# A fused state-space and feed-forward layer: operands laid out by the host, and the rows of B made in four column groups of the TensorE array

### Which function is being tuned?

```python
x = layernorm(x + mamba(x))
x = layernorm(x + ffn(x))

def mamba(x):                        # d_inner 512, 16 states
    xh, z = split(x @ W_in + b_in)
    xh = silu(depthwise_conv(xh, conv_w) + conv_b)
    B = xh @ W_x[:, 16:] + b_x[16:]  # 16 rows: "the rows of B"
    delta = softplus(xh @ W_dt + b_dt)
    h = exp(delta * -exp(A_log)) * h + delta * B * xh   # along the tokens
    return ((h.sum(states) + xh * D) * silu(z)) @ W_out + b_out

def ffn(x):                          # ternary weights, stored (out, in); hidden 1024
    h = silu(x @ w1_w.T * w1_s) * (x @ w2_w.T * w2_s)
    h = gelu(h @ h1_w.T * h1_s)
    h = gelu(h @ h2_w.T * h2_s)
    return h @ w3_w.T * w3_s
```

### What was edited?

The host hands over the tensors in other layouts: x also transposed (`x_t`), the feed-forward weights already turned into chunks, the vectors in one tensor, the weights of B padded from 16 to 32 columns. The transposes of x and of the weights, their copies and the comparisons are gone. xT is loaded by DMA. The weights are read once as integers, 22 pieces of 128x1024, whose bits are gathered by a bitwise "or" on VectorE for the flag, and they are copied within device memory (24 chunks). The rows of B are made by sixteen matmuls of 64 tokens instead of four of 256: each quarter of the tokens goes to its own 32 columns of the array and its own 32 PSUM partitions, and is stored by a DMA of its own. The tables place that work two steps later.

```diff
-    ("XT", 0): -32, ("Y01", 0): 30, ("Y23", 0): 36, ("FX", 0): 60, ("DT01", 0): -13, ("DT23", 0): 2, ("OUT", 0): 37,
-    ("PX0", 0): -28, ("PX1", 0): -28, ("BR", 0): -14, ("PZ0", 0): 4, ("PZ1", 0): -7, ("XT", 1): 4, ("Y01", 1): 54,
+    ("Y01", 0): 30, ("Y23", 0): 36, ("FX", 0): 60, ("DT01", 0): -13, ("DT23", 0): 2, ("OUT", 0): 37,
+    ("PX0", 0): -28, ("PX1", 0): -28, ("BR", 0): -12, ("PZ0", 0): 4, ("PZ1", 0): -7, ("Y01", 1): 54,
...
-    ("XT", 0): -31, ("XH", 0, 0): -27, ("YSUM", 0, 0): 20, ("Z", 0, 0): 9, ("SP_IN", 0, 0): -6,
+    ("XH", 0, 0): -27, ("YSUM", 0, 0): 20, ("Z", 0, 0): 9, ("SP_IN", 0, 0): -6,
     ("SP_OUT", 0, 0): -5, ("XH", 0, 1): -26, ("YSUM", 0, 1): 34, ("Z", 0, 1): -5, ("SP_IN", 0, 1): 3,
-    ("SP_OUT", 0, 1): 3, ("B", 0): -11, ("ROOT", 0): 40, ("NORM", 0): 58, ("FX", 0): 63, ("XT", 1): 8,
+    ("SP_OUT", 0, 1): 3, ("B", 0): -9, ("ROOT", 0): 40, ("NORM", 0): 58, ("FX", 0): 63,
...
-    ("STORE_B", 0): -10, ("LOAD_B", 0, 0): -6, ("LOAD_B", 0, 1): -4, ("LOAD_B", 0, 2): -2, ("LOAD_B", 0, 3): 0,
+    ("LOAD_XT", 0): -36, ("LOAD_XT", 1): 5, ("STORE_B", 0): -8, ("LOAD_B", 0, 0): -6, ("LOAD_B", 0, 1): -4, ("LOAD_B", 0, 2): -2,
+    ("LOAD_B", 0, 3): 0,
...
+CHECK_AT = (-29, -29, -25, -25, -25, -25, -24, -24, -24, -24, 6, 8, 10, 12, 14, 16, 18, 20, 22, 24, 26, 28)
+
+RELOAD_AT = (1, 3, 5, 7, 9, 11, 13, 15, 17, 19, 21, 23)
+
+
+LATE_AT = 8
+COPY_AT = tuple(24 + 11 * c // 6 for c in range(CHUNKS))
+RING_AT = 69
 COUNT_AT = (56, 57, 58)
...
+            def load_xT(e, b):
+                sp.dma_start(xT[:], ins["x_t"][b, bass.ds(e * P, P), :].rearrange("p (k t) -> p k t", k=KM)
+                             ).then_inc(xT_loaded, 16)
+
+            load_xT(0, 0)
+            sp.dma_start(w_in[:, :, 0:DI], ins["w_in"][:, :, 0:DI]).then_inc(w_x_in, 16)
+            sp.dma_start(vec[:], ins["vectors"]).then_inc(small_in, 16)
+            sp.dma_start(b_b[:], ins["b_b"]).then_inc(small_in, 16)
 
             def load_piece(i):
-                name, o, wide = pieces[i]
-                src = f_in[name][o * P:(o + wide) * P, :]
-                dst = stage[:, i % STAGES, 0:wide * src.shape[1]]
-                if wide > 1:
-                    dst, src = dst.rearrange("p (o k) -> p o k", o=wide), src.rearrange("(o p) k -> p o k", p=P)
+                dst = stage[:, i % STAGES, :].bitcast(F32)
+                if i < CHUNKS - 4:
+                    src = ins["w_ffn"][i]
+                else:
+                    k = 2 * (i - CHUNKS + 4)
+                    dst, src = dst.rearrange("p (c n) -> p c n", c=2), ins["w3"][k:k + 2].rearrange("c p n -> p c n")
                 sp.dma_start(dst, src).then_inc(staged[i % STAGES], 16)
 
...
+            def copy_chunk(c):
+                src = ins["w_ffn"][c] if c < CHUNKS - 4 else ins["w3"][c - CHUNKS + 4]
+                sp.dma_start(w_scratch[c][:, 0:chunk_width(c)], src).then_inc(w_copied, 16)
...
+                        e = due(p, t, SP_AT["LOAD_XT", b])
+                        if e is not None and not is_first(2 * e + b):
+                            e1, b1 = before(e, b)
+                            for key in (("PX1", b1), ("PZ0", b1), ("PZ1", b1)):
+                                wait_full(sp, e1, key)
+                                sp.sem_inc(sp_passed, 1)
+                            load_xT(e, b)
+                        e = due(p, t, SP_AT["STORE_B", b])
+                        if e is not None:
+                            n = 2 * e + b
+                            for q in range(NQ):
+                                wait(sp, b_loaded[q], 16 * n)
+                                sp.sem_inc(sp_passed, 1)
+                            wait_freed(sp, e, ("BR", b))
+                            for c in range(4):
+                                sp.dma_start(b_scratch[:, c * T // 4:(c + 1) * T // 4],
+                                             b_rows[2 * NS * c:2 * NS * c + NS, :]).then_inc(b_stored, 16)
+                            sp.wait_ge(b_stored, 64 * n + 64)
...
+                    for i in reload(p, t):
+                        sp.wait_ge(bits_put, i + 1)
+                        load_piece(i + STAGES)
+                    if isinstance(p, int):
+                        if PERIOD * p + t == LATE_AT:
+                            load_late()
+                        if PERIOD * p + t in COPY_AT:
+                            copy_chunk(COPY_AT.index(PERIOD * p + t))
+                        if PERIOD * p + t == RING_AT:
+                            sp.wait_ge(w_copied, 16 * CHUNKS)
+                            for c in range(SLOTS):
+                                load_chunk(c)
...
-            def turn_x(e, b):
-                src = wait_full(act, e, ("XT", b))
-                nc.scalar.copy(xT[:], pairs(src[:])).then_inc(freed[BANK["XT", b]], 1)
 
...
                 src = wait_full(act, e, ("BR", b))
-                wait(act, b_stored, 16 * (2 * e + b))
-                nc.scalar.activation(b_rows[:], src[:NS, 0:T], ACT.Identity, bias=b_b[:]
+                wait(act, b_stored, 64 * (2 * e + b))
+                nc.scalar.activation(b_rows[:], src[:, 0:T // 4], ACT.Identity, bias=b_b[:]
                                      ).then_inc(freed[BANK["BR", b]], 1)
 
...
-            def keep_turn(t):
-                src = wait_full_once(act, t + 1)
-                if t >= KEPT:
-                    act.wait_ge(kept_stored[t % KEPT], stored_count(t - KEPT))
-                nc.scalar.copy(kept[:, t % KEPT, :], src[:]).then_inc(rounded, 1)
...
-            def turn_weights(t):
-                i, k0 = turns[t]
-                pe.wait_ge(staged[i % STAGES], 16 * (i // STAGES + 1))
-                dst = claim_once(t + 1)
-                for j in range(4):
-                    mm = nc.tensor.transpose(dst[:, j * P:(j + 1) * P],
-                                             stage[:, i % STAGES, (k0 + j) * P:(k0 + j + 1) * P], ident[:])
-                mm.then_inc(full[ONCE[t + 1][1]], 1)
...
-                def turn_x(e, b):
-                    pe.wait_ge(x_loaded[b], 16 * e + 16)
-                    dst = claim(e, ("XT", b))
-                    for k in range(KM):
-                        for c in range(TB):
-                            mm = nc.tensor.transpose(dst[:, k * T + c * P:k * T + (c + 1) * P],
-                                                     x_tok[:, b, c, k * P:(k + 1) * P], ident[:])
-                    mm.then_inc(full[BANK["XT", b]], 1)
...
-                    wait_freed(pe, e, ("XT", b))
+                    pe.wait_ge(xT_loaded, 16 * (2 * e + b) + 16)
...
                     dst = claim(e, ("BR", b))
+
                     for k in range(G):
-                        mm = nc.tensor.matmul(dst[:NS, 0:T], w_b[:, k, :], u[:, b, k, :],
-                                              start=(k == 0), stop=(k == G - 1))
+                        for c in range(4):
+                            mm = nc.tensor.matmul(dst[2 * NS * c:2 * NS * (c + 1), 0:T // 4], w_b[:, k, :],
+                                                  u[:, b, k, c * T // 4:(c + 1) * T // 4],
+                                                  start=(k == 0), stop=(k == G - 1),
+                                                  tile_position=(0, 2 * NS * c), skip_group_check=True)
                     mm.then_inc(full[BANK["BR", b]], 1)
 
...
-            def compare_turn(t):
-                dve.wait_ge(rounded, t + 1)
-                if t >= 2:
-                    dve.wait_ge(freed[ONCE[t - 1][1]], uses_once(t - 1))
-                nc.vector.scalar_tensor_tensor(junk[:, t % 2, :], bank[ONCE[t + 1][1]][:], 0.0,
-                                               kept[:, t % KEPT, :].bitcast(F32), ALU.add, ALU.not_equal,
-                                               accum_out=differ[:, t:t + 1]).then_inc(freed[ONCE[t + 1][1]], 1)
+            nc.vector.memset(bits[:], 0).then_inc(bits_ready, 1)
+            dve.wait_ge(small_in, 32)
+
+            def put_bits(i):
+                dve.wait_ge(staged[i % STAGES], 16 * (i // STAGES + 1))
+                if i:
+                    dve.wait_ge(bits_put, i)
+                else:
+                    dve.wait_ge(bits_ready, 1)
+                nc.vector.tensor_tensor(bits[:], bits[:], stage[:, i % STAGES, :], ALU.bitwise_or).then_inc(bits_put, 1)
 
             def sum_different():
-                for k in (TURNS - 1, TURNS):
-                    dve.wait_ge(freed[ONCE[k][1]], uses_once(k))
-                nc.vector.reduce_sum(differ_all[:], differ[:], mybir.AxisListType.X).then_inc(counted, 1)
+
+                dve.wait_ge(bits_put, PIECES)
+                nc.vector.tensor_scalar(bits[:], bits[:], 0xFFF, None, ALU.bitwise_and).then_inc(masked, 1)
+                dve.wait_ge(masked, 1)
+                nc.vector.tensor_copy(dropped[:], bits[:]).then_inc(masked, 1)
+                dve.wait_ge(masked, 2)
+                nc.vector.reduce_sum(differ_all[:], dropped[:], mybir.AxisListType.X).then_inc(counted, 1)
```

(175 more changed lines are left out.)

121 lines of the change are left out of this document (19 added, 102 removed), and 9 rows, old and new, of tables (BANK, TURN_AT).

### Where does the old version spend its time?

The page is one execution under the profiler, slowest core; times in us unless marked ns, Lnnn a source line. Parts: engine busy times, 40 slices in busy tenths (PEclk is TensorE's granted clock), DMA queues, the critical chain, the costliest instruction groups (busy, mean ns, idle before and its releaser), DMA issues.

```text
span 2675.3 us, 49754 instructions
## 1 busy us (share of the span) xinstructions
PE 2518.2 (94%) x13747; PEld 2125.1 (79%) x13747; DVE 2199.0 (82%) x3804; ACT 2221.5 (83%) x4185; POOL 1988.4 (74%) x2185
## 2 busy tenths in 40 slices
PE   6778999999999999999999999999999999999986
PEld 5657888888878888888888888888888888887775
DVE  5999888897979889798897979889797988978631
ACT  5778889897988989898898989989898997989643
POOL 3667878778877877887787878878787887888632
PEclk8889999999999999999999999999999999999998
DMA  7542323333342333333233333323333333333232
GB/s 231 164 139 68 130 81 129 100 123 109 107 139 76 127 100 119 117 111 122 87 126 101 123 116 100 124 95 131 95 119 125 100 111 108 123 100 111 98 123 87
DMA packets 111130, 307.47 MB, mean 115 GB/s; under 512 B 12932, under 2 KB 34744, under 8 KB 110776
## 3 DMA queue, kind: packets, MB, share of 16 engines
q1 hardware_dynamic: 110776, 303.45, 34.3%
HBM read 274.57 MB, written 20.45 MB: 110 GB/s over the span
## 4 chain that ended last, share of the span: by engine, by line
PE 47%; DVE 20%; ACT 15%; issue 14%; POOL 3%; DVEq 1%; ACTq 0%; SPq 0%; POOLq 0%; DMA 0%
PE bank L1105 28%; DVE h L1371 10%; PE ysum L1138 7%; ACT decay L892 4%; PE bank L1092 3%; PE bank L1018 3%; PE bank L1069 2%; ACT L737 2%; DVE raw_a L1322 2%; PE bank L1044 2%; DVE bank L1255 1%; POOL drive L670 1%; PE bank L1030 1%; PE bank L1118 1%; DVE u L1255 1%
## 5 line engine op out<-in xcount | busy, mean ns | idle before, releaser
L1371 DVE TENSOR_TENSOR_SCAN h<-decay,state,drive 128x256 f32<-128x256 f32 x2048 | 1379.7, 731 | 185.0 <-ACT decay L892 143.9
L670 POOL TENSOR_TENSOR drive<-b_all,du 128x512 f32<-128x512 f32 x1024 | 1305.4, 1286 | 288.5 <-DVE h L1371 281.6
L892 ACT ACTIVATE decay<-delta,a_neg 128x256 f32<-128x256 f32 x2048 | 877.1, 468 | 114.2 <-DVE h L1371 81.4
L1138 PE MATMUL ysum<-ident,h 128*128 128x128 f32 x4096 | 528.4, 276 | 35.0 <-DVE h L1371 18.1
L1138 PEld LDWEIGHTS ysum<-ident,h 128*128 128x128 f32 x4096 | 476.7, 143 | 84.7 <-issue 23.4
L1105 PE MATMUL bank<-b_hi,ring 128*128 128x512 f32 x1024 | 414.5, 405 | 19.6 <-POOL b_lo L630 12.3
L630 POOL TENSOR_TENSOR a_lo<-raw_a,a_hi 128x1024 fp32r<-128x1024 f32 x128 | 305.4, 2387 | 162.8 <-ACT a_hi L858 146.0
L1105 PE MATMUL bank<-a_hi,ring 128*128 128x512 f32 x1024 | 408.0, 398 | 10.8 <-DVE u L1255 9.9
L1105 PE MATMUL bank<-b_lo,ring 128*128 128x512 f32 x1024 | 402.9, 393 | 0.0
L1105 PE MATMUL bank<-a_lo,ring 128*128 128x512 f32 x1024 | 400.7, 391 | 0.0
L1092 PE MATMUL bank<-fx,ring 128*128 128x512 f32 x1024 | 283.3, 412 | 15.9 <-DVEq L1312 6.2
(11 more groups left out here) (105 smaller groups left out, 3462.1 us busy)
## 6 DMA issues: line engine op xcount, KB each, us to landing
ring<-w_scratch SPq DMA_DIRECT2D x320, 512.0 KB, 3.3
b_all<-b_scratch SPq DMA_DIRECT2D x128, 512.0 KB, 5.3
ring<-w_scratch SPq DMA_DIRECT2D x64, 256.0 KB, 2.7
w_scratch<-kept SPq DMA_DIRECT2D x40, 256.0 KB, 4.5
x_tok<-in_L_attn_x SPq DMA_DIRECT2D x32, 256.0 KB, 4.7
stage<-in_L_ffn_h_w SPq DMA_DIRECT2D x16, 512.0 KB, 4.2
xr_old<-xr_new SPq DMA_DIRECT2D x16, 512.0 KB, 6.2
out<-xr_old SPq DMA_DIRECT2D x32, 256.0 KB, 2.3
```

Of the source, the lines that this page charges most:

```text
L670: nc.gpsimd.tensor_tensor(drive[:, j % PAIRS], b_all[:, st:st + 2, :], du[:, g:g + 1, :].broadcast_to([P, 2, T]), ALU.mult).then_inc(drive ...
L892: nc.scalar.activation(decay[decay_slot(t)][:, k], delta[:, g, :], ACT.Exp, scale=a_neg[:, g, st:st + 1]).then_inc(decay_done, 1)
L1138: mm = nc.tensor.matmul(ysum[:, g % 2, c, :], h[:, i % HS, k, c * P:(c + 1) * P], ident[:], start=(i % 8 == 0 and k == 0 and c == 0), stop ...
L1371: nc.vector.tensor_tensor_scan(h[:, i % HS, 2 * second + k, :], decay[decay_slot(t)][:, k], drive[:, j % PAIRS, k, :], state[:, b, g, st:s ...
```

### What were the times without the change?

| what | value |
|---|---|
| median of 3 runs | 2674.36 us (2671.99 to 2679.16) |
| profiled execution, its own time | 2677.14 us |
| its span | 2675.3 us |
| PE busy | 2518.2 us, 94% |
| DVE busy | 2199.0 us, 82% |
| ACT busy | 2221.5 us, 83% |
| POOL busy | 1988.4 us, 74% |
| DMA | 307.47 MB, mean 115 GB/s |

### What was predicted before the run?

TensorE was taken to set the pace from the second period on, VectorE in the first. The sum was 2674 - 17 (first period) - 16 (15 later periods) + 3 (before the scans) = 2644 us, range 2620 to 2668.

### Did it help?

Run time went up by 0.8%.

| | before | after |
|---|---|---|
| median | 2676.1 us (2671.99 to 2679.16, 5 runs) | 2698.06 us (2692.16 to 2701.88, 5 runs) |
| ratio after to before | | 1.008, 95% interval 1.0062 to 1.0097 |
| span of the profiled run | 2675.3 us | 2696.3 us |
| PE busy | 2518.2 us, 94% | 2464.3 us, 91% |
| DVE busy | 2199.0 us | 2210.2 us |

A forecast was written before the change was run, and what follows sets the result against it.

The forecast's parts named there:

- TensorE sets the pace; a period gains 1.2 us: Periods after the first: TensorE busy 157.5 of 160 us; removing two turns of x at 0.60 us gains 1.2 us each.
- The rows of B: take the middle, nought: Rows of B, each period: between 2.1 us more if matmuls follow each other and 1.2 us less if overlapping; taken as nought.
- one of two cases: Rows of B: the four column groups overlap, 0.25 to 0.5 us a batch, about 1.2 us less a period.
- The first period gains 17 us: First period, VectorE the limit: twelve bitwise passes, 14 us, replace 41 comparisons, 31 us, after the scans start.
- Before the scans 3 us are lost: Before the scans: VectorE takes in ten 0.5 MB pieces, rows of B wait for delta's first half; 3 us charged.
- The strongest way to slower: the small matmuls one after another, 2706 us: Rows of B: sixteen matmuls serial, weight loads exposed, 3.0 us a batch, 62 us over 15 periods; slower given 0.07.

### Why was the prediction wrong?

The prediction was 2644 us with a range of 2620 to 2668; the kernel took 2698.06 us, against 2676.1 before.

**The main cause of the outcome.** The change shifted TensorE's program so that the head of its loop over the periods came to lie 16 instructions ahead of the end of a block of 256 instructions. After each of eleven turns (jumps from the loop's end back to its head) TensorE ran seven transposes and stood 2.35 to 5.88 us for the next block, working on 1.3 to 1.6 us after that block had come in. Within this stop its clock fell from 2.4 to 1.2 GHz, for 6.8 to 10.2 us, of which it worked 2.8 to 5.5 us. With 32 idle instructions put ahead of the loop, and nothing else, the changed kernel took 2636.09 us, 62 us less than without them and 1.5% less than the kernel before (0.9852, 0.9835 to 0.9868). With 125 of them put into the kernel before, which moved its loop to the bad place, it took 2762.55 us, and had such a second stop and a fall of the clock at each turn, 256 instructions further from the program's start.

Over all eleven turns (620 to 2248 us) TensorE idled 77.8 us ahead of the transposes of the states, against 24.1 us with the 32 instructions (618 to 2184 us), and the products of delta were busy 170.7 us against 149.6, at the lower clock behind each stop; against that, 10.1 us of waiting for VectorE ahead of the products of the second hidden layer went away. Together that is 64.7 us (53.7 + 21.1 - 10.1), where the eleven periods differ by 64.5. So idle time is the larger part. How much the clock alone costs was not tried by a run of its own.

The Trainium skill, in "Runtime: NRT & Kernel Launch", section "Instruction fetch mechanics", says that instructions come in 16 KiB blocks of 256 and that a taken branch to a page that isn't held forces a fetch before execution goes on. By that rule a turn of a long loop stops the engine; the trace agrees, with 0.9 to 2.3 us at each turn of the kernel before. The second stop, when the block of the head is nearly used up, is what these runs add. Why the block behind it is asked for only 3.6 to 8.0 us after the first stays open.

**"TensorE sets the pace; a period gains 1.2 us".** That TensorE has little slack was right, but its work was not the whole of a period: 3.7 us of it were taken (two turns of x at 0.60 us, two batches of rows of B at 1.25 us) and, with the stop out of the way, the period went from 157.3 to 155.2 us. Part of the work taken came back as a wait of the products of delta for VectorE, 13.0 us over eleven periods against 0.4 before. No term stood for the place of the loop, and this is the step that failed: the periods of 160 us were taken as work alone, idle time at the turn of the loop (2.32 us, marked "issue", at one of them) was put at nothing, and so was any change of it. In place of a gain of 1.2 us, each of the eleven periods behind a turn took 3.8 us more.

**"The rows of B: take the middle, nought".** Mis-sized twice. Four matmuls were priced at 0.95 us a batch; they take 1.83, since each 32-bit matmul stands as two records (x8 for four). And the sixteen small ones overlap, which the prediction had as one of two cases: 0.58 us. With the column groups and their four stores taken back, and the loop in a good place, the period took 156.6 instead of 155.2 us. "TensorEngine Tiling (Array Packing)" of the Trainium skill, section "Key Properties", has different tiles load weights and multiply in parallel; the trace agrees, 32 records of 222 ns in 0.65 us.

**"The first period gains 17 us".** VectorE did set the pace there, but the size was wrong: the period gained 7.6 us. In that period ran 37 comparisons, not 41 (27.9 us); the twelve passes took 1385 ns each instead of 1150 (16.6 us); and the three passes over 1024 columns that make the flag, 4.5 us, were left out of the sum. VectorE's busy time, with overlaps counted once, fell by only 3.0 us (134.0 to 131.0); the other 4.6 us were idle time, which the prediction had at nearly none, and the comparisons had waited 4.8 us for ScalarE's rounding.

**"Before the scans 3 us are lost".** Wrong in sign: the first scan began at 35.4 instead of 42.2 us. The charge left out what was gained. The first input product began at 6.40 instead of 8.64 us, since xT is loaded and no longer made by transposes and a copy; and the rows of B, which took 3.59 us ahead of the first products of delta, now come behind them, so these began at 19.75 instead of 26.03 us. Of VectorE's ten passes eight were done by 29 us, ahead of a wait of 1.49 us for ScalarE, and cost nothing. The first two did cost something: VectorE's next work began behind them at 11.97 us, and its input had been ready since 11.09 us.

**"The strongest way to slower: the small matmuls one after another, 2706 us".** The time came close to that number for another reason; those matmuls were a gain.

**The sum.** With the 32 idle instructions the kernel took 2636.09 us, near the 2644 us predicted, but that is partly luck. In the trace of that run the stretch up to the first scan gained 6.9 us (3 lost in the prediction), the first period 7.7 (17 predicted), the fifteen others 30.1 (16 predicted), and the end behind the last scan 1.6.

### What carries over to other kernels?

When a kernel with a long loop changes its number of instructions, look at the turn of the loop in both traces before crediting or blaming the change: idle time marked "issue" in the middle of a group that waits for nothing, at every turn and always after the same instruction, is the sign, and one more packet on TensorE's instruction queue around the turn goes with it. It can be tried with a few dozen idle instructions ahead of the loop: 32 moved this kernel from 2698 to 2636 us. Few are better than many: behind 131 of them TensorE had idled 17.20 us, behind 32 of them 1.94 us. A change should be judged only with the head of the loop in an equally good place in both kernels, or the place of the code is measured and not the change.

### What did the runs show of the hardware that was not expected?

- One turn of TensorE's loop came with 0.9 to 3.2 us of idle time in all six kernels, and there was a second stop of 1.6 to 5.9 us in the two where 16 or 21 instructions were left in the block of the head. In the others 141 or more were left, by the same count.
- In the kernel before, idle times of 0.9 to 2.3 us at the turns were not followed by a lower clock. In the changed one TensorE stood 1.49 us, worked 0.98 us and stood 4.02 us, and the clock was at 1.2 GHz for 6.8 us from 1.3 us into that second stop on; so it was, with other lengths, at all eleven turns. A single stop was once enough: in the kernel with the column groups taken back, one of 2.05 us was followed by 3.4 us at 1.2 GHz, while one of 2.06 us in the changed kernel with 131 idle instructions ahead of the loop was not.
- The idle instructions were semaphore increments; in TensorE's record they stand 0.15 us apart. With 131, 125 and 211 of them TensorE had no matmul for 17.20, 16.01 and 29.40 us; the first twenty or so ran beside matmuls issued earlier.
- Sixteen 32-bit matmuls of 64 columns in four column groups, 128 rows deep, took 0.58 us; four of 256 columns with the same products took 1.83 us.
- A bitwise "or" of 128x1024 integers on VectorE took 1195 to 2282 ns (1224 in the median).
